# Graph attention layers: turning the masks of nine key tiles on ScalarE, one tile at a time

## What was changed

ScalarE flips one tile at a time, four steps ahead of the tile's own step, in the first 32 steps of a block. VectorE flips nothing; it waits once for each chunk of masks, at steps 0, 8, 16 and 24. The form of the operation changes with the engine: 128x256 words of 16 bits on VectorE, 128x512 bytes on ScalarE.

```diff
-        mask_words = part(wide, 64 * KB, 16 * KB, mybir.dt.uint16).rearrange("p (t k n) -> p t k n", t=TB, k=NT)
...
-        FLIP = (0, 2, 9, 17)
+        LEAD = 4
...
+            def flip(qb, kt):
+
+                act.wait_ge(mask_in[kt // KC], 16 * (qb + 1))
+                nc.scalar.activation(mask[:, :, kt, :], mask[:, :, kt, :], ACT.Copy, bias=float(EDGE_BYTE), scale=-1.0).then_inc(flipped, 1)
+
             def exps(qb, first):
                 for at, (kind, k) in enumerate(ring):
                     if kind == "output":
                         continue
+                    if k + LEAD in OWN:
+                        flip(qb, k + LEAD)
                     act.wait_ge(s_ready, STEPS * (qb + 1) + k + 1)
...
-            def flip(qb, c):
-
-                dve.wait_ge(mask_in[c], 16 * (qb + 1))
-                for kt in OWN:
-                    if kt // KC == c:
-                        words = mask_words[:, :, kt, :]
-                        nc.vector.tensor_scalar(words, words, -1.0, 257.0 * EDGE_BYTE, ALU.mult, ALU.add).then_inc(flipped, 1)
-
...
-                    if k in FLIP:
-                        flip(qb, FLIP.index(k))
+                    if r == 0 and kt % KC == 0:
+                        dve.wait_ge(mask_in[kt // KC], 16 * (qb + 1))
                     dve.wait_ge(s_exp, STEPS * qb + k + 1)
```

## The program it belongs to

```python
# layer 1: n = 4096 nodes, 8 heads of 64, adj is 0 or 1
h = jnp.maximum(_layernorm(x, axis=-1), 0.0)
keys = jnp.einsum('nj,hjk->hnk', h, Wks)
queries = jnp.einsum('nj,hjk->hnk', h, Wqs)
values = jnp.einsum('nj,hjk->hnk', h, Wvs)
atts = jnp.einsum('hqk,hmk->hqm', queries, keys) / key_dim ** 0.5
atts = atts - 1e+16 * (1.0 - adj)[None, :, :]
atts = jax.nn.softmax(atts, axis=-1)
x = x + jnp.einsum('hqm,hmk,hko->qo', atts, values, Wo)
```

## Where the time went without the edit

| | |
|---|---|
| time, median of 3 runs | 3008.54 us (3006.86 to 3011.27) |
| the profiled execution's own time | 3005.51 us |
| its span | 3003.7 us |
| TensorE busy (matmul) | 2870.0 us, 96% |
| VectorE busy | 1965.9 us, 65% |
| ScalarE busy | 1826.4 us, 61% |
| GpSimd busy | 1745.9 us, 58% |
| chain that ended last | PE 83%, DVE 6%, issue 5%, POOL 2%, ACT 2% |

### One profiled run, no edit

How to read it: one execution, slowest core, us unless ns; L and a number is a source line. 1 busy time by engine, 2 the same in 40 slices (tenths; PEclk the granted TensorE clock), 3 DMA queues, 4 the chain that set the end, 5 groups by cost and what they waited for, 6 DMA issues and landing times.

```text
span 3003.7 us, 51825 instructions
## 1 busy us (share of the span) xinstructions
PE 2870.0 (96%) x17728; PEld 1091.0 (36%) x17728; DVE 1965.9 (65%) x2226; ACT 1826.4 (61%) x1728; POOL 1745.9 (58%) x796
## 2 busy tenths in 40 slices
PE   7879999998999799999999999999999999999998
PEld 3435555554444223333323323323323332332332
DVE  7883333332444477877777777786777776787776
ACT  3442222222222478768868867886876885887785
POOL 0200000000222488879879978887987996898786
PEclk9989999998999999999999999999999999999999
DMA  7236665652001100100100010010010001001000
GB/s 213 84 124 207 192 196 188 197 168 78 32 36 38 50 4 8 39 26 5 44 26 5 19 40 15 12 33 25 8 40 26 5 26 40 8 12 38 23 1 22
DMA packets 95145, 176.64 MB, mean 59 GB/s; under 512 B 27728, under 2 KB 44112, under 8 KB 93904
## 3 DMA queue, kind: packets, MB, share of 16 engines
q1 hardware_dynamic: 94928, 173.83, 17.9%
HBM read 127.14 MB, written 46.66 MB: 58 GB/s over the span
## 4 chain that ended last, share of the span: by engine, by line
PE 83%; DVE 6%; issue 5%; POOL 2%; ACT 2%; DMA 1%; SPq 0%; DVEq 0%; ACTq 0%; POOLq 0%
PE bank L1292 27%; PE score L1256 21%; PE score L1141 14%; PE score L1220 6%; PE score L1270 5%; PE score L1208 3%; PE score L1276 3%; POOL work L513 2%; DVE work L1056 2%; ACT score L685 1%; PE score L1112 1%; PE score L1126 1%; PE bank L1126 1%; PE bank L1301 1%; DVE nodes L845 1%
## 5 line engine op out<-in xcount | busy, mean ns | idle before, releaser
L513 POOL TENSOR_TENSOR work<-work 128x1024 f32<-128x1024 f32 x672 | 1583.7, 2357 | 191.5 <-DVE work L1056 144.7
L685 ACT ACTIVATE score<-score,small 128x1024 f32<-128x1024 f32 x1024 | 1186.0, 1174 | 322.5 <-PE score L1256 301.9
L1056 DVE TENSOR_TENSOR work<-score,wide 128x1024 f32<-128x1024 f32 x736 | 883.7, 1220 | 156.9 <-ACT score L685 126.3
L1256 PE MATMUL score<-wide 64*128 64x512 f16 x6144 | 760.1, 378 | 52.7 <-DVE work L1056 45.3
L1292 PE MATMUL bank<-work,nodes 128*64 128x512 f32 x2944 | 736.7, 604 | 11.1 <-DVE work L1056 10.9
L1256 PEld LDWEIGHTS score<-wide 64*128 64x128 f16 x6144 | 254.5, 94 | 718.2 <-issue 232.7
L495 POOL TENSOR_TENSOR wide<-wide 128x512 bf16 (+1 forms) x64 | 66.4, 1038 | 769.4 <-issue 575.9
L1141 PE MATMUL score<-wide,work 128*128 128x512 f16 x2048 | 486.8, 378 | 13.6 <-DVE wide L849 13.6
L1006 DVE SCALAR_TENSOR_TENSOR work<-score,work 128x1024 f32<-128x1024 f32 x256 | 313.2, 1223 | 218.6 <-ACT score L685 218.6
L684 ACT ACTIVATE wide<-score,small 128x1024 f32<-128x1024 f32 x288 | 346.7, 1204 | 102.1 <-PE score L1270 80.3
L1292 PE MATMUL bank<-wide,nodes 128*64 128x512 f32 x1152 | 296.1, 593 | 0.0
(11 more groups left out here) (114 smaller groups left out, 1789.4 us busy)
## 6 DMA issues: line engine op xcount, KB each, us to landing
work<-in_adj_dram SPq DMA_DIRECT2D x128, 512.0 KB, 4.4
adjt_dram<-work SPq DMA_DIRECT2D x32, 512.0 KB, 5.2
wide<-adjt_dram SPq DMA_DIRECT2D x32, 512.0 KB, 3.5
nodes<-in_x_dram SPq DMA_DIRECT2D x8, 1024.0 KB, 12.7
work<-in_x_dram SPq DMA_DIRECT2D x32, 256.0 KB, 3.9
x_dram<-nodes SPq DMA_DIRECT2D x32, 256.0 KB, 4.1
q_dram<-wide SPq DMA_DIRECT2D x32, 256.0 KB, 2.0
wide<-q_dram SPq DMA_DIRECT2D x32, 256.0 KB, 2.6
```

What stands on the lines that cost most here:

```text
L513: nc.gpsimd.tensor_tensor(pool_sum, pool_sum, prob[:, shared_place(k) % PB, :, :], ALU.add).then_inc(pool_added, 1)
L685: nc.scalar.activation(sc, sc, ACT.Exp, bias=neg_shift, scale=alpha).then_inc(s_exp, 1)
L1056: nc.vector.tensor_tensor(prob[:, place % PB, :, :].rearrange("p h (t n) -> p h t n", t=TB), score[at % SB][:, :, :].rearrange("p h (t n) ...
L1256: last = nc.tensor.matmul(score[buf][:, e, :], keys[rows, ks, r, kt * P:(kt + 1) * P], qs[r][rows, s, :], start=n == 0, stop=n == 2 and kt ...
```

## A guess before measuring

TensorE was taken to set the pace in each block's first 32 steps (busy 60.06 of 66.00 us). A gain of 3.6 us a block, times eight, and 2 us lost on ScalarE: 3008.5 - 29 + 2 = 2982 us, range 2970 to 3000.

## Timing with the edit

Run time went down by 1.2%.

The kernel after the change took 2973.08 us (median of 4 runs, 2971.16 to 2975.23) against 3007.7 us of the kernel before measured beside it (median of 4): ratio 0.9884, 95% interval 0.9867 to 0.9901. That is 34.6 us less, against 27 us predicted; the time lies inside the range of 2970 to 3000 us.

What follows compares the result with a forecast made beforehand.

Steps and rivals of the forecast that it cites:

- The forecast's mechanism: First 32 steps of a block: VectorE's flip batches hold up ready scores and TensorE stands for 2.51 and 1.38 us.
- The first place: Second chunk's three flips at step 2: of TensorE's 2.51 us wait 0.6 us stays, 1.9 us a block gained.
- The second place: Last chunk's three flips, step 17: 1.4 us of TensorE's wait and 0.3 us of small waits gained a block.
- Times eight: Over the kernel's eight blocks: the gain of 3.6 us a block counted in each, 29 us in all.
- ScalarE's nine flips a block: ScalarE, first 32 steps: 0.59 us each, mostly falling into waits for scores; cost 0.2 us a block, 2 us in all.
- The rival: ScalarE's stream: all nine flips delay it in full, 42 us lost against 29 won, 3022 us; slower given 0.05.

## Afterwards

### Why the prediction was right, and which of its terms were off

**The cause.** In the kernel before, VectorE turned the masks in batches at two places where scores lay ready and TensorE, three score buffers ahead at most, had nothing left to place: three flips for 2.64 us at step 2, behind a join of 1.22 us, and three for 3.04 us at step 17. The changed kernel is 34.6 us faster because nothing stands there any more. Two things are in the change, another engine and one tile at a time (four steps ahead of its use), and either alone brings nearly all: on VectorE one at a time 33.1 us less than before, on ScalarE in the old batches 31.7 us less. With the flips left out altogether the kernel took 2972.2 us against 2973.1, so next to nothing is left of their cost. The forecast's mechanism, VectorE's batches in front of ready scores that TensorE then waits for, is the one found. Its middle of 27 us came out 8 us short through several misses, and they partly cancelled.

**What made the batches long** was a step that the forecast did not have: it took the 2.64 us of three flips as VectorE's own work. Most of it was a wait for GpSimd. Here are the third flip of that batch and GpSimd's add, in the kernel before (start us, us):

```profile
1501.34 2.37 DVE L996 TENSOR_SCALAR wide<-wide 128x256 uint16<-128x256 uint16 x1
```

```profile
1501.23 2.39 POOL L509 TENSOR_TENSOR work<-work 128x1024 f32<-128x1024 f32 x1 [5.00 <-DVE work L1013]
```

The median of all 72 flips of the kernel before is 0.226 us. This one began 0.11 us behind the add and ended 0.09 us behind its end. In the first block GpSimd is idle at that step, and the three flips there took 0.49 us. With the batch moved one step up, ahead of GpSimd's first add, it took 0.49 us in the later blocks too, and the kernel 11.4 us less. The Trainium skill, SBUF — State Buffer, "Who interferes with whom", says that `tensor_scalar` can enter a VectorE mode with two ports, that an operation in such a mode contends with GpSimd for a shared pair of ports, that the one issued first holds the pair for its whole length while the other is blocked, and that ScalarE never waits on anyone. The traces do not show the mode of a flip; their durations agree: 2.37 us for a flip on VectorE beside an add, 0.22 us without one, and 0.615 to 0.656 us for all 72 flips on ScalarE.

**The first place**, step 2 at the entry into a block, was forecast at 1.9 us a block: the wait of 2.51 us, less 0.6 us that ScalarE's flip in front of step 1's exponential was to delay the join. This term was too small. An entry is measured here from VectorE's first `own_sum` add for a block's last pair of heads to that for the next block's first pair; the seven entries give 3.3 us on average (23.2 / 7). Next to nothing of the 0.6 us was paid: without any flips the seven entries give 23.9 us, 0.1 us more each. In the changed kernel ScalarE's flip ran at 1493.53, and VectorE, which had been idle since 1493.15, began its next mask only at 1495.57:

```profile
1491.92 1.23 DVE L1005 SCALAR_TENSOR_TENSOR work<-score,work 128x1024 f32<-128x1024 f32 x1 [1.15 <-ACT score L692]
1495.57 1.22 DVE L1055 TENSOR_TENSOR work<-score,wide 128x1024 f32<-128x1024 f32 x1 [2.43 <-ACT score L692]
```

The profile names the exponential as what it waited for, but that of step 0 had ended at 1493.61, and the masks of the first chunk had been loaded some 40 us earlier. The kernel before shows an idle time of 1.8 to 2.5 us at the same place, put down to issue, in the six entries that follow a return of the loop over blocks; that the return is what takes it is read from this, and no run tested it. The rest is TensorE's clock. Behind the wait of 2.51 us it fell in some blocks of the kernel before and not in others. Two stretches of 4 us that begin behind such a wait (stretch, length, busy of PE, PEld, DVE, ACT, POOL, then the granted clock):

```profile
1752.00:1756.00 4.00, 4.00 (x14) 1.30 (x16) 1.38 (x2) 2.27 (x2) 3.92 (x2) 0.57 0.00 0
1999.00:2003.00 4.00, 4.00 (x24) 1.24 (x26) 2.15 (x2) 2.27 (x2) 3.87 (x2) 1.00 0.00 0
```

The mean of 0.57 lies near the lower of the two levels (1.2 and 2.4 GHz), and eight value matmuls took 3.47 us there and 1.88 us in the other block. Three of seven entries had such a fall. They are the three in which the change won most, 4.4, 4.0 and 4.2 us, against 2.4 to 2.9 us in the other four; with the wait gone, the granted clock is 1.00 in the last 6 us of all seven. So in these three the wait was worth about 1.6 us more than its length.

**The second place**, step 17, was forecast at 1.7 us a block (1.4 us and 0.3 us around it). The stretch that holds it gave 1.6 us in seven blocks, close to that. In the first block the batch of three took 3.01 us too, and TensorE's wait of 1.26 us behind it is gone as elsewhere; yet this stretch became 0.63 us longer. What took the gain is again TensorE's clock. At the start of this stretch it waits some 3.5 us in both kernels; first the kernel before, then the changed one:

```profile
1026.86 0.82 PE L1256 MATMUL score<-wide 64*128 64x512 f16 x6 [3.51 <-DVE work L1056]
1027.61 1.08 PE L1292 MATMUL bank<-work,nodes 128*64 128x512 f32 x4
...
1028.52 1.03 PE L1292 MATMUL bank<-wide,nodes 128*64 128x512 f32 x4
```

```profile
1030.01 0.82 PE L1255 MATMUL score<-wide 64*128 64x512 f16 x6 [3.64 <-DVE work L1055]
...
1030.76 1.40 PE L1291 MATMUL bank<-work,nodes 128*64 128x512 f32 x4
...
1031.93 1.93 PE L1291 MATMUL bank<-wide,nodes 128*64 128x512 f32 x4
```

The mean granted clock was 1.00 from 1027 to 1031 us before and 0.67 from 1030 to 1034 us after. Twelve score matmuls follow in both; the matmuls behind them began 4.02 us after the first of these rows before and 5.66 us after it with the change, 1.64 us later.

**Times eight** was one too many for the first place. The first block has no join and no running GpSimd at step 2, and nothing was to be won there. With seven at that place and eight at the other, the forecast's own terms make 7 x 1.9 + 8 x 1.7 = 27 us, and the measured ones 7 x 3.32 + 7 x 1.6 - 0.63 = 33.8 us. So the first term was 10 us too small over the kernel, and the eighth entry and the first block's clock took some 4 us of that back.

**ScalarE's nine flips a block** were forecast at 0.2 us a block, 2 us in all, because they fall into waits for scores. Each took 0.62 us (forecast 0.59, from a cast of as many elements). Leaving them out won 0.8 us by the medians and 1.2 us from the first to the last `own_sum` start of a pair. The forecast named two steps at which a flip stands in front of a double exponential, 11 and 15; by the program there are five (5, 11, 15, 21 and 25), and the cost was small all the same. The rival, by which every flip would delay the line of exponentials in full and 42 us be lost, did not come: 1.2 us of 44.8 us of flips showed in the time.

### What to carry to other kernels

Ask what an operation beside the critical chain stands in front of: here some 53 us of flips on VectorE cost 37 us in batches ahead of ready scores and 4 us one at a time, four steps early (3008.9 and 2975.9 us, against 2972.2 us without flips). Before an operation is moved to another engine for its length, put its shortest instance beside its longest and look at what the other engines do in each; moving it to another engine and spreading it out were two cures for one stall, and neither needed the other. In a loop whose engines run at fixed phases, moving one batch shifts the phase of the others, so a gain at one place can be paid back at the next (with the batch of step 2 moved one step up, 2.9 us won at the entry and 1.1 us lost behind it, a block).

### What the runs showed of the hardware

- A flip of 128x256 16-bit words on VectorE took 0.22 us beside an idle GpSimd. Those that began during an add of GpSimd, in the rows shown, ended within 0.1 us of its end and took up to 2.37 us. VectorE's 736 mask multiplications, which read PSUM and SBUF, took 1.21 to 1.23 us whatever GpSimd did.
- In the kernel before, behind a wait of TensorE of 2.51 us, the granted clock fell in three entries of seven and stayed at full speed in four. In the first block it stayed at full speed behind a wait of 3.51 us there, and fell behind one of 3.64 us in the changed kernel. What decides between them is left open.
- VectorE stood idle for 1.8 to 2.5 us in six of the seven entries of the kernel before, where the trace shows nothing that it waited for.
